# An adaLN attention block: first keys' first block in float32, V's differences taken behind the product, x on one queue

### Which function is being tuned?

```
sa, ca, ga, sb, cb, gb = silu(c) @ wmod            # six rows of 512 for each batch
h = layernorm(x) * (1 + ca) + sa
q, k, v = rope(h @ wq), rope(h @ wk), h @ wv
attn = softmax(q k^T / sqrt(128), keys j with i - 128 < j <= i)
x = x + ga * (attn @ v) @ wo
h = layernorm(x) * (1 + cb) + sb
x1, x2 = split(h @ w12 + b12)
x = x + gb * ((silu(x1) * x2) @ w3 + b3)
```

### What does the change do?

The first block of the first keys is contracted in plain float32 from h32 and the staged weights; the two parts of h are still made for the later jobs, those of this block of weights are not. V's tiles 0 and 2 are projected from h itself; tile 1's product is copied to v_own, and VectorE subtracts it in the bank before the two parts are taken. All three tiles of x go out on SP's queue. The third tile is normalised on ScalarE, the 1 is added to the scale on GpSimd, one table load of ScalarE moves, the warm-up transposes are divided otherwise, a seventh bank (part of the scores' space) is used once, the banks of the later jobs swap, and some orders change, two of them near the end. The semaphores' declarations are left out below.

```diff
@@ -62,13 +62,13 @@
 POOL_SPLITS = []
 SPLITS = [(8, 9), (10, 11, 12), (13, 14), (15, 16), (17, 18, 19), (20, 21), (22, 23), (24, 25), (26, 27), (28, 29, 30), (31, 32),
-          (33, 34, 35), (36, 37, 38), (39, 40), (41, 42), (43, 44)]
+          (33, 34, 35), (36, 37, 38), (39, 40), (41,), (42, 43, 44)]
 FIRST_JOBS = [("K", h) for h in range(4)] + [("Q", 0, 0), ("Q", 0, 1), ("V", 1, 0), ("V", 0, 0), ("Q", 1, 0)]
-EXTRA = {0: ("V", 2, 0), 1: ("K", 4), 3: ("K", 5), 5: ("V", 0, 1), 6: ("V", 1, 1), 7: ("V", 2, 1), 9: ("K", 6), 10: ("K", 7),
+EXTRA = {0: ("V", 2, 0), 1: ("K", 4), 3: ("K", 5), 5: ("V", 1, 1), 6: ("V", 0, 1), 7: ("V", 2, 1), 9: ("K", 6), 10: ("K", 7),
          11: ("Q", 7, 1)}
-LATE_JOBS = {12: [("V", 0, 2), ("V", 1, 2)], 13: [("V", 2, 2)]}
+LATE_JOBS = {12: [("V", 1, 2), ("V", 0, 2)], 13: [("V", 2, 2)]}
 SLOT_JOBS = [([("Q", (u + 3) // 2, (u + 1) % 2)] if u < UNITS - 4 else []) + ([EXTRA[u]] if u in EXTRA else [])
              + LATE_JOBS.get(u, []) for u in range(UNITS)]
@@ -81,8 +81,10 @@
 ROPE = {name: r for r, name in enumerate(ROPES)}
 VALUE = {name: v for v, name in enumerate(n for n in JOBS if n[0] == "V")}
-
-BANK = [0, 1, 2, 3, 4, 5, 0, 1, 2] + [(j + 1) % 2 for j in range(len(FIRST_JOBS) + 1, len(JOBS) + 1)]
+DIFFERENCE = {name: v for v, name in enumerate(n for n in JOBS if n[0] == "V" and n[1] != 1)}
+
+
+BANK = [0, 1, 2, 3, 4, 5, 6, 0, 1, 0, 2] + [j % 2 for j in range(len(FIRST_JOBS) + 2, len(JOBS))]
 BANK_BEFORE = [max((i for i in range(j) if BANK[i] == BANK[j]), default=None) for j in range(len(JOBS))]
 ROPE_BUF = [r % 4 if r < 4 else r % 2 for r in range(len(ROPES))]
@@ -98,7 +100,7 @@
 SOONER = (UNITS - 2, UNITS - 1)
-WARM_UP = (8, 22)
+WARM_UP = (8, 7, 3, 6)
@@ -205,8 +207,7 @@
         mod_first = over("mod_first", "early", 0, [P, 2 * KT, D], F32)
         pm = over("pm", "early", 0, [P, 2, G, P], F32R)
-        d32 = over("d32", "early", 24 * D, [P, KT, 2, P], F32)
-        dT = over("dT", "early", 8 * KT * P, [P, 2, KT, 2, P], F32R)
+        v_own = over("v_own", "early", 8 * KT * P, [P, NKV * DH], F32)
         xhat = over("xhat", "qT", 16 * D, [P, TILES, D], F32)
         h32 = over("h32", "qT", 0, [P, KT, TOK], F32)
         tri = over("tri", "rB", 0, [P, 2, P], F32)
@@ -279,7 +279,7 @@
         block = ctx.enter_context(nc.Block())
         def bank(j):
-            return [pP0, pP1, pY0, pY1, pAv, pTr][BANK[j]]
+            return [pP0, pP1, pY0, pY1, pAv, pTr, pS[:, 0:512]][BANK[j]]
         def rope_b(r, rows=slice(0, P)):
             return rB[rows, ROPE_BUF[r], :] if ROPE_BUF[r] < 2 else rB2[rows, ROPE_BUF[r] - 2, :]
@@ -368,9 +365,7 @@
                     width = V_COLS[part][1]
                     for n in [PIECE["wv", 0, 0], PIECE["wv", 0, 1]] if part == 0 else [PIECE["wv", part]]:
                         wait_split(pe, n)
-                    if t != 1:
-                        pe.wait_ge(d_done, 1)
-                    source = [hT[:, i, :, P:2 * P] if t == 1 else dT[:, i, :, t // 2, :] for i in range(2)]
+                    source = [hT[:, i, :, t * P:(t + 1) * P] for i in range(2)]
                     for k in range(KT):
                         piece, at = (("wv", 0, k // 2), (k % 2) * width) if part == 0 else (("wv", part), k * width)
                         last = mm3(bank(JOB[name])[:, 0:width], source[0][:, k, :], source[1][:, k, :],
@@ -385,6 +380,9 @@
                 pe.wait_ge(rope_done, max(ROPE["K", g], ROPE["Q", g, 1]) + 1)
                 if u:
                     pe.wait_ge(u_exp, u)
+                else:
+
+                    pe.wait_ge(v_done, VALUE["V", 1, 0] + 1)
                 for c in range(CHUNKS):
                     first = t * P + QROWS * c
                     at = window(c // 2, c % 2) + QROWS * (c % 2)
@@ -424,7 +422,8 @@
                     wait_split(pe, PIECE["wo", g, i])
                 if g == 0:
-                    pe.wait_ge(rope_done, ROPE[(("Q", 1, 0), ("K", 3))[t]] + 1)
+                    pe.wait_ge(v_done, VALUE["V", 2, 0] + 1)
+                    pe.wait_ge(rope_done, ROPE["K", 3] + 1)
                 if u == UNITS - 1:
                     pe.wait_ge(u_plo, UNITS)
                     for o, cols in zip(last_banks, COL_HALVES):
@@ -458,23 +457,28 @@
                 nc.tensor.transpose(pY1[:, 0:P], ident[:], ident[:])
             for t in range(TILES):
-                if t < TILES - 1:
-                    pe.wait_ge(ln_norm, t + 1)
-                else:
-                    pe.wait_ge(ln_norm_last, 1)
+                pe.wait_ge(ln_norm, t + 1)
                 for k in range(KT):
                     last = nc.tensor.transpose(ln_banks[k][:, t * P:(t + 1) * P], xhat[:, t, k * P:(k + 1) * P], ident[:])
                     if t == TILES - 1:
                         last.then_inc(ln_tr, 1)
+                for _ in range(WARM_UP[2] if t == 1 else WARM_UP[3] if t == 2 else 0):
+                    nc.tensor.transpose(pY1[:, 0:P], ident[:], ident[:])
             for k in range(KT):
                 pe.wait_ge(ln_act, k + 1)
+                if k == 0:
+                    pe.wait_ge(wk0_s[0], 16)
+                    for h in range(4):
+                        nc.tensor.matmul(bank(h)[:, 0:TOK], stage[:, 0, h * DH:(h + 1) * DH], h32[:, 0, :], start=True, stop=False,
+                                         skip_group_check=True)
+                    continue
                 pe.wait_ge(h_done, k + 1)
-                pe.wait_ge(wk0_lo, k + 1)
+                pe.wait_ge(wk0_lo, k)
                 for h in range(4):
                     at = (k % 2) * 512 + h * DH
                     last = mm3(bank(h)[:, 0:TOK], wr[:, k // 2, 0, at:at + DH], wr[:, k // 2, 1, at:at + DH], hT[:, 0, k, :],
-                               hT[:, 1, k, :], k == 0, k == KT - 1)
+                               hT[:, 1, k, :], False, k == KT - 1)
                     if k == KT - 1:
                         last.then_inc(job_pe, 1)
                 if k == 1:
@@ -636,7 +640,11 @@
             def value_hi(name):
                 _, t, part = name
                 first, width = V_COLS[part]
-                act.wait_ge(job_pe, JOB[name] + 1)
+                if t == 1:
+                    act.wait_ge(job_pe, JOB[name] + 1)
+                    nc.scalar.copy(v_own[:, first:first + width], bank(JOB[name])[:, 0:width])
+                else:
+                    act.wait_ge(v_diff, DIFFERENCE[name] + 1)
                 nc.scalar.copy(vS[:, 0, t, first:first + width], bank(JOB[name])[:, 0:width]).then_inc(v_hi, 1)
             def result_hi(u):
@@ -684,14 +692,12 @@
                 act.dma_start(mod_late[:, b % 2], mods_in[2 * KT + b]).then_inc(m_late_s[b % 2], 16)
             act.dma_start(csil[0:1, :], c_in).then_inc(c_in_s, 16)
-            act.dma_start(xs[:, 1, :], xs_in[1]).then_inc(x_s[1], 16)
             act.wait_ge(b_ones, 1)
             nc.scalar.copy(ones[:], ones32[:]).then_inc(b_ones, 1)
             act.wait_ge(c_bc, 1)
             nc.scalar.activation(csil[:], pY0[:], ACT.Silu).then_inc(c_row, 1)
-            nc.scalar.activation(spare[:, 0:1], ones32[:, 0:1], ACT.Exp)
-            for t in range(TILES - 1):
+            for t in range(TILES):
                 act.wait_ge(ln_off, t + 1)
                 nc.scalar.activation(xhat[:, t, :], xs[:, t, :], ACT.Identity, bias=mv[:, t, 2:3], scale=mv[:, t, 3:4]
                                      ).then_inc(ln_norm, 1)
@@ -700,29 +706,29 @@
                 act.wait_ge(wk0_s[k], 16)
                 nc.scalar.copy(wr[:, k // 2, 0, at], stage[:, k // 2, at]).then_inc(wk0_hi, 1)
-            keys_hi(0)
             for k in range(KT):
                 act.wait_ge(ln_tr, k + 1)
                 act.wait_ge(mod_one, k + 1)
+                act.wait_ge(mod_done, 2 * k + 2)
                 nc.scalar.activation(h32[:, k, :], ln_banks[k], ACT.Identity, bias=modc[:, SA + k:SA + k + 1],
                                      scale=modc[:, CA + k:CA + k + 1]).then_inc(ln_act, 1)
                 act.wait_ge(ln_act, k + 1)
                 nc.scalar.copy(hT[:, 0, k, :], h32[:, k, :]).then_inc(ln_hi, 1)
                 if k < KT - 1:
                     keys_hi(k + 1)
+                if k == 0:
+                    nc.scalar.activation(spare[:, 0:1], ones32[:, 0:1], ACT.Exp)
             split(2)
             split(3)
-            act.wait_ge(d_sub, 1)
-            nc.scalar.copy(dT[:, 0], d32[:]).then_inc(d_hi, 1)
             swap(("K", 0))
             swap(("K", 1))
             split(4)
             split(5)
             swap(("Q", 0, 0))
             swap(("Q", 0, 1))
-            swap(("K", 2))
             split(6)
             value_hi(("V", 1, 0))
+            swap(("K", 2))
             swap(("K", 3))
             value_hi(("V", 0, 0))
             split(7)
@@ -768,8 +774,6 @@
                     spread_gates()
                 if u in SOONER:
                     exps(u)
-                if u == UNITS - 2:
-                    normalise(u)
```

(69 more changed lines are left out.)

### Where does the old version spend its time?

How to read it: one execution, slowest core, us unless ns; L and a number is a source line. 1 busy time by engine, 2 the same in 40 slices (tenths; PEclk the granted TensorE clock), 3 DMA queues, 4 the chain that set the end, 5 groups by cost and what they waited for, 6 DMA issues and landing times.

```text
span 225.7 us, 4444 instructions; the slowest of 8 cores (221.1 to 225.7 us)
## 1 busy us (share of the span) xinstructions
PE 207.1 (92%) x1229; PEld 183.0 (81%) x1229; DVE 168.8 (75%) x314; ACT 150.5 (67%) x356; POOL 78.1 (35%) x80
## 2 busy tenths in 40 slices
PE   6848999899879999999988999999999997998994
PEld 3738998798779998989987798999898785786783
DVE  4099889778687787868778796877899757776544
ACT  2357778376998787887868879777778578422210
POOL 3010045233424624232453443525562603320500
PEclk9965999999999999999999999999999999999999
DMA  4899457415347462472655526372377603000002
GB/s 121 237 338 322 153 193 293 142 53 173 100 128 248 138 240 86 118 260 97 195 186 180 175 107 185 129 248 67 123 211 255 217 22 93 0 4 0 0 3 93
DMA packets 12381, 33.47 MB, mean 148 GB/s; under 512 B 1595, under 2 KB 2371, under 8 KB 12358
## 3 DMA queue, kind: packets, MB, share of 16 engines
q1 hardware_dynamic: 9232, 27.53, 36.7%
q10 hardware_dynamic: 3126, 5.66, 8.4%
HBM read 32.65 MB, written 0.54 MB: 147 GB/s over the span
## 4 chain that ended last, share of the span: by engine, by line
PE 62%; ACT 10%; issue 9%; DVE 8%; DMA 4%; POOL 4%; ACTq 1%; DVEq 0%; POOLq 0%
PE pP L327 8%; PE pP L329 7%; PE pP L328 7%; PE pY L327 6%; PE pY L328 6%; PE pY L329 6%; PE pS L392 6%; DMA xs<-x_tiles 4%; PE pAv L327 3%; PE pAv L329 3%; PE pAv L328 3%; PE pTr L416 3%; ACT pr L663 2%; ACT rB L634 2%; POOL pr L1182 1%
## 5 line engine op out<-in xcount | busy, mean ns | idle before, releaser
L1176 POOL TENSOR_SCALAR_AFFINE_SELECT pm<-pT 128x512 fp32r<-128x512 f32 x32 | 33.4, 1043 | 69.5 <-ACT pT L654 42.6
L843 DVE TENSOR_TENSOR wr<-stage,wr 128x1024 fp32r<-128x1024 f32 x44 | 54.5, 1245 | 3.9 <-ACT wr L623 3.7
L623 ACT CAST wr<-stage 128x1024 fp32r<-128x1024 f32 x44 | 46.1, 1056 | 0.4 <-issue 0.2
L327 PE MATMUL pP<-hT,wr 128*128 128x256 f32 (+1 forms) x128 | 39.2, 307 | 1.7 <-DVE hT L952 1.7
L329 PE MATMUL pP<-hT,wr 128*128 128x256 f32 (+1 forms) x128 | 38.0, 297 | 0.0
L328 PE MATMUL pP<-hT,wr 128*128 128x256 f32 (+1 forms) x128 | 38.0, 297 | 0.0
L327 PEld LDWEIGHTS pP<-hT,wr 128*128 128x128 f32 x128 | 24.9, 195 | 2.1 <-issue 2.1
L1189 POOL TENSOR_TENSOR rB<-rB,tabQ 128x512 f32<-128x512 f32 x16 | 21.0, 1314 | 14.3 <-ACT rB L634 14.2
L663 ACT ACTIVATE pr<-pS,mx 128x128 f32<-128x128 f32 x64 | 22.6, 366 | 3.8 <-DVE mx L881 3.6
L327 PE MATMUL pY<-wr,oT 128*128 128x512 f32 x60 | 23.8, 397 | 1.2 <-DVE oT L890 1.2
L328 PEld LDWEIGHTS pP<-hT,wr 128*128 128x128 f32 x128 | 25.0, 195 | 0.0
(11 more groups left out here) (224 smaller groups left out, 490.4 us busy)
## 6 DMA issues: line engine op xcount, KB each, us to landing
stage<-weight_pieces SPq DMA_DIRECT2D x44, 512.0 KB, 4.3
mod_late<-wmod_blocks ACTq DMA_DIRECT2D x16, 256.0 KB, 3.5
mod_first<-wmod_blocks SPq DMA_DIRECT2D x8, 256.0 KB, 9.7
stage<-weight_pieces SPq DMA_DIRECT2D x4, 256.0 KB, 9.9
xs<-x_tiles SPq DMA_DIRECT2D x2, 256.0 KB, 4.1
grow<-gate_rows ACTq DMA_DIRECT2D x1, 512.0 KB, 3.8
tabK<-rope_tables SPq DMA_DIRECT2D x1, 384.0 KB, 9.2
xs<-x_tiles ACTq DMA_DIRECT2D x1, 256.0 KB, 9.0
```

Source lines behind the costliest of these rows:

```text
L327: nc.tensor.matmul(o, hi_l, hi_r, start=start, stop=False, skip_group_check=True)
L623: nc.scalar.copy(wr[:, n % RING, 0, :], stage[:, n % STAGES, :]).then_inc(w_hi, 1)
L843: nc.vector.tensor_tensor(wr[:, n % RING, 1, :], stage[:, n % STAGES, :], wr[:, n % RING, 0, :], ALU.subtract).then_inc(w_lo, 1)
L1176: last = nc.gpsimd.affine_select(out=pm[:, part], in_=pT[:, part], compare_op=op, fill=0.0, base=0, pattern=[[0, G], [sign, P]], channel_m ...
```

### How fast was the old version?

| what | value |
|---|---|
| median of 3 runs | 225.14 us (224.72 to 226.04) |
| the profiled execution: its own time; span of its slowest core (core 0) | 227.37 us; 225.7 us |
| spans of cores 0 to 7 in it | 225.7, 221.1, 224.4, 223.3, 223.4, 223.8, 223.8, 222.6 us |
| busy on core 0: PE, DVE, ACT, POOL | 92%, 75%, 67%, 35% of the span |
| core 0, 10 to 20 us: PE busy, granted clock, DVE busy | 4.92 of 10 us, 0.65, 8.61 of 10 us |
| core 0, 20 to 25 us: PE busy, granted clock, DVE busy | 5.00 of 5 us, 0.68, 4.60 of 5 us |
| core 0, 70 to 150 us: PE busy, granted clock | 78.09 of 80 us, 1.00 |
| core 5, 16 to 30 us: PE busy, granted clock, DVE busy | 13.66 of 14 us, 1.00, 12.46 of 14 us |

### What happened to the run time?

Slower: a run takes 2.8% more time than it did.

| what | before | after |
|---|---|---|
| median of 6 runs each | 225.25 us | 232.61 us (229.8 to 235.05) |
| ratio, 95% interval | | 1.0277 [1.0215, 1.0338] |
| spans of the 8 cores in the profiled execution | 221.1 to 225.7 us | 224.8 to 227.9 us |
| the profiled execution's own time | 227.37 us | 229.8 us |

The changed kernel is slower by 2.8%, some 6 us. In a later comparison on another chip it was slower by 1.5% (ratio 1.0145 [1.0061, 1.0229]).

A forecast was written before the change was run, and what follows sets the result against it. TensorE was taken to bound the kernel from 70 us, so an earlier start would last. On cores 5 and 6, 1 to 1.5 us (first blocks), 2 (differences) and 0.3 (end) made some 3.5 us; forecast 221.8 us, between 219.2 and 224.3.

The forecast's parts named there:

- later differences of V: In the units: six small operations each on two engines, said to lie off TensorE's path for the most part; no size given.
- x on one queue: At the start: the late tile of x should come at about 6 us, over 4 us sooner on core 0, about 1.4 on core 5.
- The float32 block: First block of keys: needs h alone, not its low part, 1.6 us sooner; some 0.5 us more of TensorE at full clock.
- The differences of h: Ahead of the first scores: differences of 1.22 and 2.31 us go, replacements cost perhaps 1.5 us; 2 us gained in the sum.
- The end: Changed orders at the end of the kernel, forecast to save 0.3 us on cores 5 and 6.
- The other side: At the start: shorter warm-up, float32 block at half clock, longer VectorE queue; lead lost, 226.5 us; slower by over 0.5%: 0.08.

### Why was the prediction wrong?

The forecast was 221.8 us, faster by 1.5%; the measured time is 232.61 us, slower by 2.8%.

**The main cause, and the step that failed.** The prediction said that the later differences of V "lie off TensorE's path for the most part". They do not. The change projects V of tiles 0 and 2 from h itself and subtracts tile 1's product in the bank afterwards, where before a difference of h was projected. With that put back ahead of the product, and all else of the change kept, the kernel took 222.47 us, 0.9866 of before; with the subtraction behind it took 1.0277 of before, and 1.0145 on another chip, each against before on the same chip. So this part costs 2.8 to 4.1%, 6 to 9 us, and turns a gain of 1.3% into the loss. The largest single place is unit 13 of the units 0 to 15: there ScalarE's cast of V's last piece waits 4.14 us for VectorE's subtraction, the exponentials of the unit stand behind that cast, and TensorE waits 3.87 us for the exponentials. The unit took 11.1 us where it had taken 7.07. With only the exponentials put ahead of that cast, the unit took 8.29 us and the kernel 226.31 us, 1.0021 of before. That is 1.2% below the 1.0145 and 2.6% below the 1.0277 of the kernel with the stall, 3 to 6 us; the profile behind the higher figure also had a low clock at the start, which the order in unit 13 cannot explain. I had counted the operations (a later subtraction takes 0.42 us) and not the order in which two engines hand a piece to each other. Before, ScalarE needed TensorE alone for a piece; now it needs VectorE, with whatever VectorE has queued ahead, and everything behind on ScalarE waits as well. The Trainium skill says of it, in "PSUM — Partial Sum Buffer", section "Engine vs sequencer instructions", that the queues of ScalarE, VectorE and GpSimdE are strict FIFO; the trace agrees, with the row maximum ready at 173.54 us and the exponentials started at 176.57 us.

**What the stall drew behind it.** TensorE is idle for 3.87 us, and the granted clock behind it goes to its lower level for most of what follows: 0.57 between 178 and 182 us on core 4, where before it was 1.00. The eight score matmuls of unit 14 took 2.24 us in the chain; eight such took 1.09 us before. With the exponentials first the wait is 1.05 us and the clock stays at 1.00. The store of the bias, issued by ScalarE behind the late piece, becomes a wait of 2.98 us in that kernel; issued earlier it goes, and unit 14 shrinks by 0.7 us on core 4. Without the stall, V's differences still cost 3.8 us (226.31 against 222.47 us), and 3.2 us of it show on core 4: units 13 and 14 are 1.2 and 1.4 us longer, and units 1 and 8 together 1.1 us, with 0.5 us won back in unit 2.

**x on one queue.** Right on core 0, which was to gain over 4 us: it has its last tile at 7.23 us and not at 11.63, and unit 0 starts there at 40.91 us instead of 44.28 us. On core 5 the forecast was 1.4 us. Its second tile came 2.0 us sooner (5.38 instead of 7.38 us), but the third only 0.9 us (7.37 instead of 8.27 us), and h 0.2 us.

**The float32 block.** This step failed too: the lead of the first block was to be a gain of 1 to 1.5 us on cores 5 and 6. The block does start sooner, by 4.97 us on core 0 and 1.2 us on core 5 (13.20 instead of 14.43 us), but the lead was lost within the next blocks. The job that follows the first keys begins at 25.86 us on core 5 (23.38 before) and at 25.21 us on core 4 (24.81 before). The block itself is about as long as forecast: on core 0 its two halves of 1.4 us each make some 0.4 us more than the 2.4 us of the split block on core 5 before. VectorE now stands idle in between (1.37, 0.26 and 0.87 us for ScalarE's high part of h on core 5), and ScalarE waits 0.85 us for the sums of VectorE: the low part of a block now stands between the two sums of the next. That this order is the reason is read from the timelines and was not tried alone. The table load of ScalarE there was tried: moved ahead of the normalisation it is worth about 0.2 us.

**The differences of h.** I had put 2 us on their removal ahead of the first scores. With the new banks and orders kept, the stretch from the first job of queries to unit 0 took 14.36 us on core 4 with them restored, and 14.08 us without them: 0.3 us. Being on the chain before did not make them worth their length. The stretch had taken 15.93 us. What went, with and without them, is TensorE's wait for the bank that K's rotation still held, 1.61 us on core 4 and 2.51 us on core 5. The banks, the seventh one and VectorE's order in this stretch were no term of my sum; which of them removed the wait was not tried alone, nor was the removal of the differences with the old banks.

**The end.** I had given its orders 0.3 us; from the start of unit 15 on, core 4 takes 44.4 us before, 42.5 us with the differences ahead and 42.2 us after, 1.8 to 2.1 us less. Which of the changed orders does it was not tried.

**The other side.** The strongest way to a slower kernel was said to be a float32 block at half clock, behind a shorter warm-up, giving 226.5 us. It did not happen: from 12 to 16 us the clock was 1.00 on cores 0, 4 and 5. A low clock came later in the profile of the changed kernel, 0.82 from 32 to 48 us on core 4, where unit 0 started at 40.25 us; on the second chip, with the same kernel, it was 1.00, unit 0 started at 39.32 us, and the kernel was still slower than before. So it is not the main cause. So two errors of the sum had opposite signs: with V's differences put back ahead, the start and the end together gave 3.8 us on core 4, about the 3.5 us that I had forecast in all, by luck, since it came by other terms; and the part that I had set aside took 6 to 9 us.

### What carries over to other kernels?

When an operation is moved from one engine to a pair of them, look not at its length but at what stands behind the wait in the queue that now waits: the critical work of that engine (here the exponentials) has to be issued ahead of it. A unit whose length is the same on all cores, and that grows on all of them by the same amount (here from 7.1 to between 11.1 and 11.2 us), points to an order in the program and not to transfers or the clock. And a bundle of changes is best taken apart before it is given up: one part of this one cost more than all the others together brought.

### What was not expected of the hardware?

The granted clock had a value between its two levels over a long stretch in which TensorE never paused: 0.81 in each two microseconds from 34 to 46 us on core 4, and 1.00 again from 48 us, with TensorE still busy. Twelve matmuls of 128x512 took 3.15 us there and 2.72 us at 1.00. It came on all four cores of both dies in this one profile (on core 0 from 32 to 40 us), and neither when the same kernel was profiled on another chip nor in the two kernels that differ from it only in unit 13. The Trainium skill, "TensorE: Matmul & The Clock Gate", section "Seeing it yourself", names a peak-current limit that takes a whole die to 13/16 of 2.4 GHz; 0.81 agrees with that figure, and no run here shows what sets it off. The mean granted clock of four of the other runs of that first comparison, 0.95 to 0.99 on their cores, was about that of the profiled one (0.97 to 0.99), so the stretch may have been in all of them; no profile shows it. How much of the difference between 1.0277 and 1.0145 it makes is left open.
